# Macaron block on one core: the opening half's second tangent product is issued inside the first attention group

## The diff under test

The last entry of `IN_FIRST` is taken out of the opening work; `project_at` gives it back in group 0 behind score step 0. Group 0 gets a table of its own, in which the two turned tiles (`x`) come behind steps 2 and 4 instead of 0 and 3, and the first query and key products (`y`) behind 6 and 7 instead of 5 and 6. The normalisation of the next half, which VectorE does at this `t`, moves with it (`step` in `vector`). All later groups keep their tables.

```diff
         IN_FIRST = {0: (("x", 0), ("x", 1)), 2: (("y", 0, 0),), 4: (("y", 0, 1),), 8: (("v", 0),), 11: (("v", 1),), 15: (("t", 0),),
-                    18: (("v", 2),), 21: (("v", 3),), 25: (("y", 1, 0),), 28: (("y", 1, 1),), 42: (("t", 1),)}
+                    18: (("v", 2),), 21: (("v", 3),), 25: (("y", 1, 0),), 28: (("y", 1, 1),)}
         IN_GROUP = ({0: ("x", 0), 3: ("x", 1), 5: ("y", 0, 0), 6: ("y", 0, 1), 13: ("t", 0), 18: ("v", 0), 21: ("v", 1), 23: ("v", 2)},
-                    {5: ("y", 1, 0), 6: ("y", 1, 1), 9: ("v", 3), 15: ("t", 1)})
+                    {5: ("y", 1, 0), 6: ("y", 1, 1), 9: ("v", 3), 15: ("t", 1)},
+                    {2: ("x", 0), 4: ("x", 1), 6: ("y", 0, 0), 7: ("y", 0, 1), 13: ("t", 0), 18: ("v", 0), 21: ("v", 1), 23: ("v", 2)})
...
             if g == GROUPS - 1:
                 return [("o", q)] if q < IN_ATTENTION else []
-            what = IN_GROUP[g % 2].get(q) if 0 <= g < HOSTS else None
+            if g == 0 and q == 0:
+                return [("t", FIRST_LATER, 1)]
+            what = (IN_GROUP[2] if g == 0 else IN_GROUP[g % 2]).get(q) if 0 <= g < HOSTS else None
             return [what[:1] + (half_in(g),) + what[1:]] if what else []
```

## The program it belongs to

```python
def heads(W, b):                       # x: layer-normalised, 4 x 1024 x 256; 16 heads of 16
    y = jnp.einsum('bsd,ed->bse', x, W) + b
    return y.reshape(B, S, H, Hd).transpose(0, 2, 1, 3)
Q = heads(Wq, bq); K = heads(Wk, bk); V = heads(Wv, bv)
scores = jnp.einsum('bhid,bhjd->bhij', Q, K) / scale
QJ = jnp.einsum('bhid,hde->bhie', jnp.tanh(Q), J_attn)          # the "tangent" product
delta = jnp.einsum('bhie,bhje->bhij', QJ, jnp.tanh(K))
scores = scores + lambda_attn * delta
scores = jnp.where(causal, -jnp.inf, scores)
out = jnp.einsum('bhij,bhjd->bhid', jax.nn.softmax(scores, axis=-1), V)
```

## The kernel as it stood

| | us |
|---|---|
| time, median of 3 executions (lowest, highest) | 1597.59 (1595.5, 1605.68) |
| span of the profiled execution, first to last instruction | 1576.1 |
| own time of the profiled execution | not recorded apart from the three above |
| TensorE busy | 1439.2 (91%) |
| VectorE busy | 1022.7 (65%) |
| ScalarE busy | 712.3 (45%) |
| GpSimd busy | 684.3 (43%) |
| mean granted clock of TensorE | 0.961 |

### One profiled run, no edit

One profiled execution on the slowest core, in us unless ns is written; L12 is line 12 of the kernel. 1 busy time (PEld: TensorE's weight loads), 2 busy tenths in 40 slices (PEclk: granted clock), 3 DMA queues, 4 the chain that ended last, 5 costly groups with the idle time before them and its releaser, 6 DMA issues. The chain is left out here.

```text
span 1576.1 us, 25755 instructions
## 1 busy us (share of the span) xinstructions
PE 1439.2 (91%) x8992; PEld 1095.1 (69%) x8992; DVE 1022.7 (65%) x2609; ACT 712.3 (45%) x1117; POOL 684.3 (43%) x650
## 2 busy tenths in 40 slices
PE   4699999999877599999999999999986999999998
PEld 3589988989765355555555555555555888989997
DVE  7855665655386677776777778887367566565554
ACT  5333333333232156666666666666563333333332
POOL 1375556564524433333333331323403655656643
PEclk9799999999988699999999999999987999999999
DMA  9444443442378926666666668672064444345422
GB/s 307 131 106 98 94 88 64 92 101 28 67 216 201 316 76 169 168 169 169 169 168 169 154 169 242 161 218 100 29 204 148 101 96 87 67 94 101 93 37 25
DMA packets 125720, 208.61 MB, mean 132 GB/s; under 512 B 24424, under 2 KB 86376, under 8 KB 122536
## 3 DMA queue, kind: packets, MB, share of 16 engines
q1 hardware_dynamic: 88984, 160.06, 35.3%
q0 software_dynamic: 30720, 38.46, 14.9%
q10 hardware_dynamic: 5904, 8.66, 1.9%
HBM read 126.36 MB, written 84.64 MB: 134 GB/s over the span
## 5 line engine op out<-in xcount | busy, mean ns | idle before, releaser
L2089 ACT ACTIVATE a_wts<-a_s_psum 128x1024 f32<-128x1024 f32 (+1 forms) x384 | 301.0, 809 | 183.9 <-PE a_s_psum L2221 181.9
L1964 DVE CUSTOM_DVE_ANT_0 a_m_psum<-a_m_psum,mask 128x128 f32<-128x128 f32 (+1 forms) x492 | 238.7, 501 | 130.2 <-PE a_m_psum L2187 122.5
L2187 PE MATMUL a_m_psum<-a_kp,a_qp 96*128 96x512 f32 (+2 forms) x737 | 272.2, 398 | 20.5 <-DVE a_parts L1964 6.5
L2187 PEld LDWEIGHTS a_m_psum<-a_kp,a_qp 96*128 96x128 f32 x737 | 140.0, 192 | 130.1 <-DVE a_parts L1964 52.5
L1913 POOL TENSOR_SCALAR_AFFINE_SELECT a_wts<-a_wts 128x512 f32<-128x512 f32 x128 | 78.4, 637 | 328.0 <-ACT a_wts L2089 328.0
L1032 ACT ACTIVATE e_act_a<-e_a_psum 128x512 f32<-128x512 f32 (+1 forms) x192 | 101.2, 527 | 259.9 <-PE e_a_psum L1109 259.9
L2221 PE MATMUL a_s_psum<-a_qp,a_kp 97*128 97x512 f32 (+2 forms) x768 | 210.6, 356 | 0.4
L243 POOL DMA_INDIRECT e_slots<-normalized,e_token x160 | 168.7, 1054 | 81.7 <-issue 47.2
L949 DVE TENSOR_TENSOR e_hid<-e_act_a,e_g_psum 128x512 f32<-128x512 f32 (+1 forms) x192 | 114.5, 596 | 131.8 <-PE e_g_psum L1109 127.5
L1128 PE MATMUL e_o_psum<-e_w_hi,e_h_hi 128*128 128x256 f32 x640 | 183.2, 286 | 0.0
L890 POOL DMA_INDIRECT out<-e_res,e_sum_row x80 | 126.5, 1581 | 126.6 <-ACT e_res L1044 113.5
(11 more groups left out here) (292 smaller groups left out, 2757.3 us busy)
## 6 DMA issues: line engine op xcount, KB each, us to landing
packs<-x_res SPq DMA_DIRECT2D x48, 512.0 KB, 5.9
e_w_raw<-in_W_in SPq DMA_DIRECT2D x16, 1024.0 KB, 6.7
a_qp<-packs SPq DMA_DIRECT2D x15, 1024.0 KB, 8.1
a_kp<-packs SPq DMA_DIRECT2D x15, 1024.0 KB, 14.0
e_w_raw<-in_W_out SPq DMA_DIRECT2D x16, 512.0 KB, 8.6
normalized<-r_xn SPq DMA_DIRECT2D x16, 512.0 KB, 4.6
packs<-q_pack SPq DMA_DIRECT2D x16, 512.0 KB, 6.8
a_qp<-packs SPq DMA_DIRECT2D x16, 512.0 KB, 10.1
```

What stands on the lines that cost most here:

```text
L1964: nc.vector.tensor_tensor_reduce(products, products, c["mask"][:, QC - width:], 1.0, MASKED, ALU.add, ALU.max, top).then_inc(max_read, 1)
L2089: nc.scalar.activation(wts[(u * NS + s) % 2][:, j, 0:w], s_ps[q % 2][:, 0:w], ACT.Exp).then_inc(weighed, 1)
L2187: nc.tensor.matmul(m_ps[bank((n, h, z))][:, 0:stream], qp[n % NB][0:PACK, h, qt * P:(qt + 1) * P], kp[n % NB][0:PACK, h, part * QC:part * ...
```

## Measured

New time over old: 0.996, so close to no change.

| | before | after |
|---|---|---|
| time, median of 20 executions each | 1603.66 us | 1595.99 us |
| lowest, highest | 1592.37, 1608.32 | 1587.55, 1602.11 |
| ratio, 95% interval | | 0.996 [0.9942, 0.9978] |
| span of the profiled execution | 1576.1 | 1599.4 |
| own time of the profiled execution | not recorded apart | 1601.12 |

What follows compares the result with a forecast made beforehand. At the opening's end neither products nor reads bind TensorE; it stands idle 12.5 us, held by GpSimd's split. Gain 13.5 us less about 3.5 was put at 10 to 11, giving 1587 us, range 1581.5 to 1594.

Steps and rivals of the forecast that it cites:

- The gap closes, worth 13.5 us: End of the opening: maximum products run inside TensorE's 12.5 us wait, so the first score starts roughly 13.5 us earlier.
- the pace of the moved work: End of the opening: VectorE, 9.38 us busy there, bounds the moved maximum products, which reach the score at about 534.
- the split still ends about when it did: GpSimd's split for the moved tangent product was to end near 535.4 still.
- The fear that the second group's loads might be late: Strongest opposing case: late loads or negated maxima keep the gap, and product and norm cost 3 us more: 1601 us.
- About 3.5 us given back: Inside the first group: tangent product, split wait, norm and late clearing together cost about 3.5 us of the 13.5.
- tangent product 1.3 us plus 1 us of waiting for its split: First group: the moved tangent product costs TensorE about 1.3 us, and waiting for GpSimd's split about 1 us.
- norm 1.4 us: First group: VectorE's norm of the next half, four tiles, takes 1.4 us and holds up its bank reads.
- 1 us for a late clearing: First group: GpSimd clears the first diagonal blocks near 550, which may hold the first mix for 1 us.
- The turned tiles only shift: First group: the turned tiles only move to later steps; no cost or gain was given for them.
- Nothing behind it hides the gain: Behind the first group: nothing until the end hides the loss or the gain, a saving of 10 to 11 us.

## Afterwards

### Why the prediction missed its range

The main cause of the outcome: in the opening TensorE stood still for 12.5 us because the tangent product, next in its order, waited for a split on GpSimd that itself waited 21.4 us for a store. With the product issued later, 20 maximum products and two turns run in that time, and the first score starts 14.2 us earlier. Most of it, 8.6 us, is given back in the first group, so that 5.5 us remain in the trace and 0.4% in the time; the forecast had 3.5 us given back. In the trace that is the stretch from ScalarE's second negated row of the opening, ahead of all that moved, to its first copy of a mixed output, behind all that moved: 53.4 us before, 47.9 after. Inside it, "weights" below are the exponentials that ScalarE takes of each score.

Point by point:

- **The gap closes, worth 13.5 us: right.** It was 14.2. In the gap's place the pace of the moved work is VectorE's, as forecast (busy 11.79 of 12.6 us), and the split still ends about when it did (0.7 us earlier, on the old trace's scale). The fear that the second group's loads might be late did not come true; no wait for them is in the trace.
- **About 3.5 us given back: this is the step that failed.** It was 8.6: half of it, 4.3 us, between the weights of the first and of the sixth score (9.54 us before, 13.85 after), and 4.3 us from there to the first copy (12.57 before, 16.89 after). The forecast had the terms tangent product 1.3 us plus 1 us of waiting for its split, norm 1.4 us, and 1 us for a late clearing. These add up to 4.7 and not to 3.5, so its own terms gave a saving of 8.8 us and not of 10 to 11. The tangent product took 1.3 us, and TensorE did not wait for the split.
  - *The clearing.* The product now lies in the group, so ScalarE scales it only after step 1, GpSimd splits it after that, then does two fills of 7.07 us together, and only then clears the blocks that the first mix needs. The time of the clearing was forecast well (550; 551.0 on the old trace's scale), but TensorE waited 2.18 us there, not 1. With the fills moved behind the clearing the stretch fell by 2.2 us (47.88 to 45.67): shown.
  - *The norm.* It took 3.70 us instead of 1.38, one of its four instructions up to 1.36 us instead of 0.41, because GpSimd's splits ran beside it; put back to where GpSimd is idle it took 1.37. The Trainium skill, page "SBUF — State Buffer", section "Who interferes with whom", says that `tensor_scalar` can use the port pair that VectorE shares with GpSimd, and that one of the two then waits for the other's whole instruction; the trace agrees, with 0.41 us alone and up to 1.36 us beside GpSimd's splits. But moving the norm alone shortened the stretch by only 0.16 us, since TensorE then waited 3.2 us for the clearing.
  - *The clock: a term that the sum lacked.* In the moved work TensorE waits for VectorE's reads, and its granted clock falls to the lower of its two levels, 0.50 of 2.4 GHz; in the three us ahead of the fall TensorE was busy 0.84, 0.84 and 0.11 us. It stays near that level in the first steps of the group (0.55 over the 19 us from the last negated row, of which TensorE is busy 14.8). With the early norm and the late fills it took 12.35 us from the weights of the first score to those of the sixth; with one or two useless small products behind each late piece of the opening, which kept the clock at 0.99 to 1.00 that far, it took 9.35, and with three of them 9.00: 3.0 us or more, shown. In the stretch 2.7 us of this remain (45.8 to 43.1), which the times are too coarse to show. Not all of the low clock is the change's doing: before it the clock was 0.66 over the 17.3 us from the last negated row. The Trainium skill, page "TensorE: Matmul & The Clock Gate", section "What's actually happening", says that the lower level is the default and that activity releases it; the trace agrees, with 0.55 in the first steps without the useless products and 0.99 with them.
  - *None of the three alone is the give-back.* The norm alone took 0.2 us off the change's stretch of 47.9 us, the fills alone 2.2. The one or two products alone made it 1.2 us longer: the opening's end took 1.6 us more, and in the group TensorE ran into a wait of 3.5 us for VectorE behind its norm (2.2 us in the change), and the clock fell at its end. All three together took 4.8 us off (43.1). That norm and fills together (45.8) are no better than the fills alone (45.7), I put down to slower products that fill the removed wait; no run takes that apart.
  - *What is left.* With all three it still takes 2.6 us more than before from the first weights to the first copy (24.7 against 22.1). None of it lies up to the sixth weights (9.35 against 9.54), where the tangent product and the norm are done with. It lies behind them (15.36 against 12.57), where the clock is low (0.60 around the first mix, 1.00 before the change) and the first mix takes 1.91 us against 1.05. How much of it is the clock and how much the new order of the first query and key products stays open.
- **"The turned tiles only shift": wrong by 1.6 us, in the change's favour.** Left at their old steps, the first of them makes TensorE wait 3.41 us for the norm, and the stretch was 49.5 us.
- **Nothing behind it hides the gain: borne out as far as the times can tell.** The gain of 5.5 us is still 5.0 at the last copy of the attention (1144.90 before, 1149.95 after, whose trace was already 10.08 us late at the start of the stretch), and the time shows 3.5 to 9.3.
- **The time itself** was 1597.59 less 10.6. The base was a median of three executions; twenty give 1603.66. Base and saving missed the same way: the forecast was 1587, its range ended at 1594, and the time is 1595.99. Of the 9.0 us between forecast and time the base makes 6.1; from the base of 1603.66 the same forecast would have been 1593. The rest is the smaller saving: 6.4 us by the ratio, six tenths of what was forecast, or 7.7 between the medians. A range of 12.5 us had no room for a base whose three executions lay 10 us apart.

### What to carry to other kernels

Work that fills a gap is paid for where it goes: follow each of its helpers on the other engines (here a split and a norm) to what queues up behind them in the new place, and ask which first consumer needs that. Several small waits and a low TensorE clock can hide one another; taking away one can show little, so judge them together, from a stretch between two landmarks of the trace rather than from the total. And take the base of a forecast from more than three executions, or give the range the base's spread.

### What the runs showed of the hardware

- TensorE's clock fell without a long pause (busy 0.84, 0.84 and 0.11 us in the three us ahead of the fall) and stayed low while work kept coming: over the 12.6 us of moved maximum products it has 11.44 us busy in the records, at 0.50. With one or two products of no use behind each of the last 34 pieces of the opening it stayed at 1.00, for 1.6 us more of opening; with three it stayed at 1.00 too, and the opening took 9.9 us more.
- Two fills of one partition with 4096 elements took 3.5 us each on GpSimd, as long as almost three of its 128x512 subtractions (1.27 us).
- VectorE's four norms of 128x256 took 1.37 us with GpSimd idle and 3.4 to 3.7 us beside GpSimd's splits.
